# Finding the routed token sets of a two-layer transformer kernel: a bitwise search with prefix sums in place of a rank for every token

## The chip, the cores and the metric

The kernel runs on one core of a Trainium2 chip. The metric is the time of one execution on the device in microseconds (us). The core has a matrix engine (TensorE, PE in the rows), VectorE (DVE), ScalarE (ACT), GpSimd (POOL) and SyncE (SP), which issues transfers. Each engine runs its own instructions in order, and semaphores tie the engines together. A name with a q (DVEq, PEq) is the engine's sequencer: it waits for a semaphore there.

## The reference, cut to what matters

Two adaLN blocks over x of 2 x 2048 x 256. Everything up to the last sub-layer is the same in both kernels. The last sub-layer is a local attention over windows of 128 tokens for all tokens ("light"), and beside it a full attention ("heavy") among tokens that a router picks: 256 queries and 512 keys for each of the two sequences.

```python
def coor_descent(s, k):
    def body(_, ab):                       # 50 times
        a = EPS * (logk - logsumexp((s + b) / EPS, axis=-1, keepdims=True))
        b = -relu(s + a)
        return (a, b)
    ...
    return exp((s + a + b) / EPS)

def route(x, routing_token, num_tokens):
    s = einsum('bnd,d->bn', x, routing_token)
    scores = coor_descent(s, min(num_tokens * FETCH_K, x.shape[1]))
    sel_scores, sel_idx = top_k(scores, num_tokens)
    ...

light_out = light_local_attn(x, gamma_light, wq_light, wkv_light, wo_light)
scores_q,  idx_q  = route(x, q_routing_token, 256)
scores_kv, idx_kv = route(x, kv_routing_token, 512)
heavy = heavy_attn(x[idx_q], x[idx_kv], ...)
return light_out + zeros.at[idx_q].set(heavy)
```

The order within a picked set does not matter: keys are summed over, and each query row is written back by its own index. Equal scores go to the lower token index.

## The kernel before

Phases follow each other with a meeting of all engines in between: modulation, mix, two feed-forward and projection phases, attention, route scores (`rts`), light (`lgt`) and heavy (`hvy`). The change is all in the light phase (`phase_light`, from 2191 to 2743 us of the trace) and in the class `Descent` that it uses.

The light phase cuts the tokens into 8 chunks of 512, and each chunk into 4 windows of 128. `pe_chunk`, `act_chunk` and `dve_chunk` write the same sequence out for three engines. In a window TensorE turns the softmax rows (L2018), makes the scores of the next window (L1961), multiplies by the values (L2037) and by the output weights (L2053). Between these it makes the projections of the next chunk (L1919, L1931), which `share` spreads over the windows: the first window has the two transposes of the input and two query units, the last has four value units. One chunk needs 12 units of projection. Their results go through four PSUM slots (`pu`), which ScalarE empties. ScalarE also takes the exponentials (L1971, eight with a sum each), after it has emptied the value product (L2091). VectorE takes the row maxima (L1979), normalises (L2162, L2163) and adds the result onto x (L2150, L2152).

The router's 50 descent steps run beside this: `AHEAD` of them ahead of the first chunk, then three in each window of the first four chunks, which are a hardware loop (`Fori`). A step is a partial sum on VectorE (L1769), a product with a matrix of ones on TensorE (L1774) that adds over the partitions, a logarithm on ScalarE (L1777), five small dependent VectorE operations (L1788 to L1781) and an exponential (L1764). All four problems (two sequences, queries and keys: R4 = 4 rows of 2048 scores, held as 128 x 4 x 16) go through one step together.

After the loop the scores are final. The last four chunks are written out, and each ranks one of the four rows: 16 broadcasting transposes lay all 2048 scores of that row out in each partition (`pe_row`, L1819, and `act_row`, L1827), and `dve_rank` compares each of the 16 columns of scores with all 2048 (L1837 and L1839, whose two widths add up to 2048) and counts ties of the own 128 (L1841). VectorE's order puts two of these 16 steps between maximum and normalisation of each window and two after it. `scatter_rows` on GpSimd then writes each token's row to its rank in DRAM, 16 indirect transfers for one row, with all ranks out of range dropped. The set of the last chunk is scattered in the heavy phase, and that phase's SyncE loads the sets (`hvy_X`).

A `Chain.link` ends an operation with a semaphore on which the next VectorE operation waits.

## Time and profile before

| | us |
|---|---|
| median of three runs (2872.33 to 2878.38) | 2875.17 |
| the profiled execution's own time | 2878.16 |
| its span, first to last instruction | 2876.4 |
| light phase, four looped chunks | 2234 to 2479 |
| light phase, four ranking chunks | 2479 to 2743 |
| heavy phase | 2743 to 2876.4 |

Over the span TensorE is busy for 81%, VectorE for 64%, ScalarE for 47% and GpSimd for 7%. These shares mix stages with different limits; the light phase has to be read window by window. Each number is the time of one engine in one profiled execution. Time in which an engine stands idle costs something only where another one waits for it in turn.

### The profile page before, as it was taken

To read this page: it belongs to the slowest core of one execution; us is meant where nothing else is said; L and a number is where in the kernel's file an instruction comes from. 1 tells how busy PE (TensorE), PEld (TensorE's weight loads), DVE (VectorE), ACT (ScalarE), POOL (GpSimd) and SP (SyncE) were. 2 spreads that over 40 slices of the span, in tenths; PEclk is the share of its full clock that TensorE was granted. 3 is DMA by queue.
4 is the path that set the end of the run, shared out by engine and by line. 5 is a ranking of instruction groups with operands and counts; after the bars stand their busy time and mean duration, and the time that the engine had idled before them with its cause. 6 is when DMAs were issued, how large, how long until landed. Compare 5 with 4: busy or idle time off the path is not lost. (4 is left out here: it accounts for less than half of the span.)

```text
span 2876.4 us, 47882 instructions
## 1 busy us (share of the span) xinstructions
PE 2320.7 (81%) x14351; PEld 1260.2 (44%) x14351; DVE 1838.8 (64%) x4007; ACT 1356.1 (47%) x2976; POOL 190.7 (7%) x339
## 2 busy tenths in 40 slices
PE   5669999857898856999999999999544888787568
PEld 2335565544556421334334444343332555554335
DVE  4788886532222447788788878886384444699933
ACT  2345555423331530666666666667422455544334
POOL 0011110000000000000000000000000000022220
PEclk7889999988999975999999999999877889988779
DMA  3000000010000132111110110100100000000010
GB/s 114 12 22 15 15 8 15 8 37 15 0 0 0 66 113 69 34 35 27 33 35 24 27 36 23 35 2 2 39 0 30 8 9 8 8 12 12 16 37 8
DMA packets 82157, 72.71 MB, mean 25 GB/s; under 512 B 21398, under 2 KB 79311, under 8 KB 81910
## 3 DMA queue, kind: packets, MB, share of 16 engines
q1 hardware_dynamic: 74998, 65.80, 7.7%
q0 software_dynamic: 3648, 2.15, 0.4%
q8 instruction: 118, 1.93, 0.3%
q10 hardware_dynamic: 3264, 1.77, 0.2%
q14 instruction: 129, 1.06, 0.1%
HBM read 50.05 MB, written 25.79 MB: 26 GB/s over the span
## 5 line engine op out<-in xcount | busy, mean ns | idle before, releaser
L1388 DVE TENSOR_REDUCE att_mx<-att_MX 128x1 f32<-128x512 f32 (+3 forms) x1280 | 704.9, 604 | 143.6 <-DVEq L1386 114.6
L1375 ACT ACTIVATE att_Pr<-att_ST 128x512 f32<-128x512 f32 (+3 forms) x1280 | 581.3, 541 | 299.4 <-ACTq L1374 278.5
L1257 PE MATMUL att_MX<-att_K,att_Q 48*128 48x512 bf16 (+3 forms) x1280 | 346.1, 362 | 78.1 <-PEq L1256 67.8
L1281 PE MATMUL att_ST<-att_Q,att_K 51*128 51x512 bf16 (+7 forms) x2560 | 339.6, 349 | 9.1 <-PEq L1279 7.7
L1301 PE MATMUL att_OV<-att_Pr,att_Vg 128*32 128x512 f32 (+3 forms) x2560 | 303.0, 545 | 0.1
L1257 PEld LDWEIGHTS att_MX<-att_K,att_Q 48*128 48x128 bf16 x1280 | 99.6, 94 | 392.4 <-issue 373.4
L1281 PEld LDWEIGHTS att_ST<-att_Q,att_K 51*128 51x128 bf16 (+1 forms) x2560 | 140.4, 94 | 92.8 <-issue 45.5
L500 PE MATMUL mix_pF<-mix_xm,cmw_Wfk 128*128 128x512 f32 x256 | 121.3, 626 | 19.7 <-DVE mix_xm L735 10.2
L926 PE MATMUL ffn_pF<-ffn_fT,ffn_w1T 128*128 128x512 f32 x256 | 117.7, 617 | 17.8 <-PEq L924 17.8
L965 DVE TENSOR_TENSOR ffn_o<-ffn_pO,ffn_b 128x256 f32<-128x256 f32 x32 | 13.6, 425 | 164.9 <-DVEq L964 164.9
L518 PE MATMUL mix_pO<-cmw_Wfv,mix_kf 128*128 128x256 f32 x512 | 112.1, 380 | 2.5 <-ACT mix_sg L571 2.5
L1971 ACT ACTIVATE lgt_Pr<-lgt_pS,lgt_mx 128x128 f32<-128x128 f32 x256 | 90.2, 379 | 49.8 <-ACTq L1969 49.8
L942 PE MATMUL ffn_pO<-ffn_w2T,ffn_g 128*128 128x256 f32 x512 | 111.7, 379 | 0.0
L518 PEld LDWEIGHTS mix_pO<-cmw_Wfv,mix_kf 128*128 128x128 f32 x512 | 96.7, 190 | 16.7 <-ACT mix_sg L571 3.4
L942 PEld LDWEIGHTS ffn_pO<-ffn_w2T,ffn_g 128*128 128x128 f32 x512 | 96.8, 190 | 13.3 <-issue 0.5
L479 PE MATMUL mix_pK<-mix_hT,mix_Wb 128*128 128x512 f32 x192 | 100.1, 603 | 0.0
L1645 PE MATMUL rts_pA<-rts_Wo,rts_aT 128*128 128x256 f32 x128 | 47.5, 551 | 62.7 <-PEq L1641 62.7
L562 ACT ACTIVATE mix_kf<-mix_pF 128x512 f32<-128x512 f32 x64 | 37.5, 595 | 128.3 <-PE mix_pF L500 128.3
L1931 PE MATMUL lgt_pu<-lgt_xT,lgw_Wq 128*128 128x512 f32 x128 | 75.5, 746 | 27.1 <-PEq L1923 27.1
L1265 PE MATMUL att_MX<-att_above,att_pick 64*128 64x128 bf16 x1024 | 95.9, 224 | 0.0
L500 PEld LDWEIGHTS mix_pF<-mix_xm,cmw_Wfk 128*128 128x128 f32 x256 | 50.6, 201 | 83.9 <-issue 57.6
L1839 DVE TENSOR_SCALAR_CACHE_REDUCE lgt_junk<-lgt_R,lgt_score 128x2048 bf16<-128x2048 f32 (+7 forms) x64 | 85.9, 1342 | 0.5
(312 smaller groups left out, 3764.7 us busy)
## 6 DMA issues: line engine op xcount, KB each, us to landing
qk_pieces<-qkv_piece SPq DMA_DIRECT2D x48, 256.0 KB, 2.6
att_Q<-qk_pieces SPq DMA_DIRECT2D x384, 32.0 KB, 1.8
att_K<-qk_pieces SPq DMA_DIRECT2D x336, 32.0 KB, 1.8
mix_xin<-in_x SPq DMA_DIRECT2D x8, 512.0 KB
mix_xres<-in_x SPq DMA_DIRECT2D x8, 512.0 KB, 3.7
out<-x SPq DMA_DIRECT2D x8, 512.0 KB, 3.0
mod_wmod<-in_L_wmod SPq DMA_DIRECT2D x2, 1536.0 KB, 10.3
ffw_w<-in_w SPq DMA_DIRECT2D x2, 1024.0 KB, 7.1
```

What stands on the lines that cost most here:

```text
L479: mm = pe.matmul(pK[:, o], W[shift][n][:, q, o * P:(o + 1) * P], hT[:, s, q, 1 - shift:CH + 1 - shift], start=(q == shift == 0), stop=(q = ...
L500: mm = pe.matmul(pF[:, o % 2], Wfk[:, q, o * P:(o + 1) * P], xm[:, 0, q], start=(q == 0), stop=(q == KD - 1))
L518: mm = pe.matmul(pA[:, j], kf[:, q, j * P:(j + 1) * P], Wfv[:, q], start=(q == 0), stop=(q == KH - 1))
L926: mm = pe.matmul(pF[:, m % 4], w1T[:, k, m * P:(m + 1) * P], fT[:, s, k], start=(k == 0), stop=(k == KD - 1))
L942: mm = pe.matmul(pO[:, j % 2, 0:D], g[:, s, k, j * P:(j + 1) * P], w2T[:, k], start=(k == 0), stop=(k == KH - 1))
L1257: mm = pe.matmul(MX[:, (u[0] + half) % 3, 0:cols], Q[k, 0, mxg[1], c, p, rr * P:(rr + 1) * P], K[k, 0, mxg[1], w, p, 0:cols], start=True, ...
L1265: mm = pe.matmul(MX[:, (u[0] + half) % 3, rr * P:(rr + 1) * P], pick[k, part], above2[k, part], start=False, stop=(part == 1))
L1281: mm = pe.matmul(ST[:, 2 * p + half, r0:], K[k, part, eg[1], n // CT, p, n % CT * P:(n % CT + 1) * P], Q[k, part, eg[1], c, p, r0:], start ...
L1301: mm = pe.matmul(OV[32 * h:32 * h + 32, r0:], Vg[:, eg[1], n, h], Pr[:, e % 2, h, r0:], start=(e == HEADS_AT[c]), stop=(e == ENDS[c]), til ...
L1375: act.activation(Pr[:, e % 2, 2 * half + p, r0:], ST[:, 2 * p + half, r0:], ACT.Exp).then_inc(p_ready, 1)
L1388: return dve.tensor_reduce(mx[:, c % 2, half, p, rr, w:w + 1], MX[:, (u[0] - 1) % 3, 0:cols], AX.X, ALU.max)
L1971: last = act.activation(Pr[:, w % 2, h], pS[:, w % 2, h], ACT.Exp, bias=mx[:, w % 2, h:h + 1], accum_out=den[:, w % 2, h:h + 1])
```

## The change

Ranks of all tokens are no longer counted. The change looks instead for the value of the score at place 256 (or 512) of each row, from the top bits down, three bits in a round, for all four rows at once. In a round `dve_count` puts the eight possible next digits behind the bits found so far (`cand`), compares the scores with all eight (`over`, 128 x 4 x 8 x 16) and sums the 16 columns of a partition (`here`). `pe_count` adds over the partitions with the matrix of ones, `act_count` copies the 32 totals, and `dve_step_down` keeps the largest candidate that still has enough scores at or above it (`best`). Ten rounds fix 30 bits. Round 10 takes the scores above and those equal to the value, and sums the equal ones in token order (a triangular matrix on TensorE for the partitions, a scan on VectorE for the columns) so that only as many ties are kept as are needed. Round 11 sums the chosen tokens in the same way, which gives each its place; the others get a place out of range (`FAR`).

All twelve rounds stand in the first chunk after the loop, three in a window, in the places of the descent steps. The other three chunks have neither rounds nor ranks. GpSimd scatters set 0 after the input copy of chunk 6, and sets 2, 1 and 3 after that of chunk 7. The digits 0 to 7 come by a transfer at the start of the light phase, and VectorE makes the table of shifted digits there.

```diff
@@ -1547,6 +1547,9 @@
 R4 = 2 * B
 FETCH = 9.0 / 8.0
 ITERS = 50
+BITS, DIGITS = 30, 8
+ROUNDS = BITS // 3
+FAR = 8192.0
...
+        self.tri = r.sb("tri", [P, P])
+        self.digit = r.sb("digit", [P, DIGITS])
...
     def dve_start(self, dve, c, bank):
         dve.memset(self.ones[:], 1.0)
-        dve.memset(self.cnt[:], 0.0)
+        dve.memset(self.best[:], 0.0)
+        dve.memset(self.go_on[:], 1.0)
+        dve.wait_ge(self.digit_in, 16)
+        for r in range(ROUNDS):
+            dve.tensor_scalar(self.tried[:, r], self.digit[:], float(1 << (BITS - 3 * (r + 1))), None, ALU.mult)
+        dve.drain()
+        dve.memset(self.go_on[:, :, 0:1], 0.0)
...
-        dve.sem_inc(self.scores_final, 1)
...
-    def pe_row(self, pe, bank, n, q):
-        for j in range(CT):
-            mm = pe.transpose(bank[:, j * P:(j + 1) * P], self.score[:, n, q * CT + j:q * CT + j + 1].broadcast_to([P, P]),
-                              self.ident[:])
-        return mm
-
-    def act_row(self, act, bank, n, q):
-        if q == 0:
-            act.wait_ge(self.r_free, 1)
-            act.sem_inc(self.r_free, -1)
-        return act.activation(self.R[:, n % 2, q * CH:(q + 1) * CH], bank, ACT.Copy)
-
-    def dve_rank(self, dve, n, j):
-
-        Rn, sj = self.R[:, n % 2], self.score[:, n, j:j + 1]
-        if j == 0:
-            dve.wait_ge(self.r_ready, 1)
-            dve.sem_inc(self.r_ready, -1)
-        dve.drain()
-        if j:
-            dve.tensor_scalar(self.junk[:, 0:j * P], Rn[:, 0:j * P], sj, 0.0, ALU.is_ge, ALU.add,
-                              accum_out=self.cnt[:, n, j, 0:1])
-        dve.tensor_scalar(self.junk[:, j * P:T], Rn[:, j * P:T], sj, 0.0, ALU.is_gt, ALU.add,
-                          accum_out=self.cnt[:, n, j, 1:2])
-        dve.scalar_tensor_tensor(self.tie[:], Rn[:, j * P:(j + 1) * P], sj, self.lower[:],
-                                 ALU.is_equal, ALU.mult, accum_out=self.cnt[:, n, j, 2:3])
-        if j == TT - 1:
-            dve.drain().then_inc(self.r_free, 1)
-            dve.tensor_reduce(self.rank[:, n], self.cnt[:, n], AX.X, ALU.add)
-            dve.drain()
-            dve.tensor_copy(self.idx[:, n], self.rank[:, n]).then_inc(self.idx_ready, 1)
+    def dve_count(self, dve, c, r):
+
+        score = self.score[:]
+        if r < ROUNDS:
+            c.link(dve.tensor_tensor(self.cand[:].bitcast(I32), self.best[:].bitcast(I32).broadcast_to([P, R4, DIGITS]),
+                                     self.tried[:, r].unsqueeze(1).broadcast_to([P, R4, DIGITS]), ALU.bitwise_or))
+            c.link(dve.tensor_tensor(self.over[:], score.unsqueeze(2).broadcast_to([P, R4, DIGITS, TT]),
+                                     self.cand[:].unsqueeze(3).broadcast_to([P, R4, DIGITS, TT]), ALU.is_ge))
+            dve.tensor_reduce(self.here[:], self.over[:], AX.X, ALU.add).then_inc(self.count_ready, 1)
+        elif r == ROUNDS:
+            best = self.best[:].broadcast_to([P, R4, TT])
+            dve.tensor_tensor(self.gt[:], score, best, ALU.is_gt)
+            dve.tensor_tensor(self.eq[:], score, best, ALU.is_equal)
+            dve.drain().then_inc(self.count_ready, 1)
+
+    def pe_count(self, pe, bank, r):
+        pe.wait_ge(self.count_ready, r + 1)
+        if r < ROUNDS:
+            return pe.matmul(bank[:, 0:R4 * DIGITS], self.ones[:], flat(self.here[:]), start=True, stop=True)
+        if r == ROUNDS:
+            pe.wait_ge(self.consts, 2)
+            pe.matmul(bank[:, 2 * R4 * TT:3 * R4 * TT], self.ones[:], flat(self.gt[:]), start=True, stop=True)
+        pe.matmul(bank[:, 0:R4 * TT], self.tri[:], flat(self.eq[:]), start=True, stop=True)
+        return pe.matmul(bank[:, R4 * TT:2 * R4 * TT], self.ones[:], flat(self.eq[:]), start=True, stop=True)
+
+    def act_count(self, act, bank, r):
+        n = R4 * DIGITS if r < ROUNDS else (3 if r == ROUNDS else 2) * R4 * TT
+        act.activation(self.tot[:].rearrange("p a r t -> p (a r t)")[:, 0:n], bank[:, 0:n], ACT.Copy).then_inc(self.tot_ready, 1)
+
+    def dve_step_down(self, dve, c, r):
+
+        dve.wait_ge(self.tot_ready, r + 1)
+        sizes = ((0, NQ), (1, NKV))
+        if r < ROUNDS:
+            tot = self.tot[:].rearrange("p a r t -> p (a r t)")[:, 0:R4 * DIGITS].rearrange("p (r d) -> p r d", r=R4)
+            for n, size in sizes:
+                rows = slice(n * B, (n + 1) * B)
+                last = dve.scalar_tensor_tensor(self.cand[:, rows], tot[:, rows], float(size), self.cand[:, rows], ALU.is_ge, ALU.mult)
+            c.link(last)
+            c.link(dve.tensor_reduce(self.best[:, :, 0], self.cand[:], AX.X, ALU.max))
+            return
+        inside, columns, over = self.tot[:, 0], self.tot[:, 1], self.tot[:, 2]
+        if r == ROUNDS:
+            dve.tensor_reduce(self.above[:], over, AX.X, ALU.add)
+        c.link(dve.tensor_tensor_scan(flat(self.inc[:]), flat(self.go_on[:]), flat(columns), 0.0, ALU.mult, ALU.add))
+        c.link(dve.tensor_tensor(self.inc[:], self.inc[:], columns, ALU.subtract))
+        c.link(dve.tensor_tensor(self.inc[:], self.inc[:], inside, ALU.add))
+        if r == ROUNDS:
+            c.link(dve.tensor_tensor(self.inc[:], self.inc[:], self.above[:].unsqueeze(2).broadcast_to([P, R4, TT]), ALU.add))
+            for n, size in sizes:
+                rows = slice(n * B, (n + 1) * B)
+                last = dve.scalar_tensor_tensor(self.eq[:, rows], self.inc[:, rows], float(size), self.eq[:, rows], ALU.is_lt, ALU.mult)
+            c.link(last)
+            dve.tensor_tensor(self.eq[:], self.eq[:], self.gt[:], ALU.add)
+            dve.drain().then_inc(self.count_ready, 1)
+        else:
+            c.link(dve.scalar_tensor_tensor(self.inc[:], self.eq[:], -FAR, self.inc[:], ALU.mult, ALU.add))
+            dve.tensor_scalar(self.idx[:], self.inc[:], FAR, None, ALU.add)
+            dve.drain().then_inc(self.idx_ready, 1)
...
-    pool.wait_ge(S["idx_ready"], n + 1)
+    pool.wait_ge(S["idx_ready"], 1)
...
-        def dve_chunk(dve, c, s, i, nxt, descend, ranks=None):
+        def dve_chunk(dve, c, s, i, nxt, descend, select=False):
             for w in range(CT):
                 if descend:
                     rt.dve_sum(dve)
+                if select:
+                    rt.dve_count(dve, c, PER * w)
                 if w < CT - 1 or nxt:
                     dve_max(dve, c, (w + 1) % CT)
-                if descend:
-                    rt.dve_step(dve, c)
-                    rt.dve_sum(dve)
-                if ranks is not None:
-                    for j in range(2):
-                        rt.dve_rank(dve, ranks, w * CT + j)
-                if w < CT - 1 or nxt:
-                    dve_normalise(dve, c, (w + 1) % CT)
-                if descend:
-                    rt.dve_step(dve, c)
-                    rt.dve_sum(dve)
-                if ranks is not None:
-                    for j in range(2, CT):
-                        rt.dve_rank(dve, ranks, w * CT + j)
+                for k in range(1, PER):
+                    if descend:
+                        rt.dve_step(dve, c)
+                        rt.dve_sum(dve)
+                    if select:
+                        rt.dve_step_down(dve, c, PER * w + k - 1)
+                        rt.dve_count(dve, c, PER * w + k)
+                    if k == 1 and (w < CT - 1 or nxt):
+                        dve_normalise(dve, c, (w + 1) % CT)
...
-                    if n >= B * UP + 2:
-                        scatter_rows(pool, S, n - B * UP - 2)
-                scatter_rows(pool, S, 2)
+                    if n == B * NC - 2:
+                        scatter_rows(pool, S, 0)
+                for n in (2, 1, 3):
+                    scatter_rows(pool, S, n)
...
+                sp.dma_start(rt.digit[:], ins["iota"][0:DIGITS].partition_broadcast(P)).then_inc(rt.digit_in, 16)
...
-                pe.wait_ge(rt.scores_final, 1)
-                for q in range(CT):
-                    pe_row(pe, q, 0, q)
                 for n in range(R4):
-                    pe_chunk(pe, n % 2, n < R4 - 1, n < R4 - 1, False, n + 1 if n < R4 - 1 else None)
+                    pe_chunk(pe, n % 2, n < R4 - 1, n < R4 - 1, False, n == 0)
...
-                scatter_rows(pool, S, R4 - 1)
```

Three places in the order of the engines. First VectorE, from the end of the scores to the second maximum of the first chunk after the loop; before:

```order
1174 L1799 TENSOR_SCALAR lgt_w<-lgt_t 128x64
1175 L1804 TENSOR_SCALAR lgt_e<-lgt_score 128x64
1176 L1806 TENSOR_TENSOR xn<-lgt_score,lgt_e 128x32 x2
1177 L1979 TENSOR_REDUCE lgt_mx<-lgt_pS 128x8
1178 L1980 TENSOR_SCALAR lgt_mx<-lgt_mx 128x8
1179 L1839 TENSOR_SCALAR lgt_junk,lgt_cnt<-lgt_R,lgt_score 128x2048
1180 L1841 SCALAR_TENSOR_TENSOR lgt_tie,lgt_cnt<-lgt_R,lgt_score,lgt_lower 128x128
1181 L1837 TENSOR_SCALAR lgt_junk,lgt_cnt<-lgt_R,lgt_score 128x128
1182 L1839 TENSOR_SCALAR lgt_junk,lgt_cnt<-lgt_R,lgt_score 128x1920
1183 L1841 SCALAR_TENSOR_TENSOR lgt_tie,lgt_cnt<-lgt_R,lgt_score,lgt_lower 128x128
1184 L2162 RECIPROCAL lgt_den<-lgt_den 128x8
1185 L2163 TENSOR_TENSOR lgt_Pr<-lgt_Pr,lgt_den 128x1024
```

and with the change:

```order
1179 L1822 TENSOR_TENSOR xn<-lgt_score,lgt_e 128x32 x2
1180 L1835 TENSOR_TENSOR lgt_cand<-lgt_best,lgt_tried 128x32
1181 L1837 TENSOR_TENSOR lgt_over<-lgt_score,lgt_cand 128x512
1182 L1839 TENSOR_REDUCE lgt_here<-lgt_over 128x32
1183 L2021 TENSOR_REDUCE lgt_mx<-lgt_pS 128x8
1184 L2022 TENSOR_SCALAR lgt_mx<-lgt_mx 128x8
1185 L1868 SCALAR_TENSOR_TENSOR lgt_cand<-lgt_tot,lgt_cand 128x16 x2
1186 L1870 TENSOR_REDUCE lgt_best<-lgt_cand 128x4
1187 L1835 TENSOR_TENSOR lgt_cand<-lgt_best,lgt_tried 128x32
1188 L1837 TENSOR_TENSOR lgt_over<-lgt_score,lgt_cand 128x512
1189 L1839 TENSOR_REDUCE lgt_here<-lgt_over 128x32
1190 L2213 RECIPROCAL lgt_den<-lgt_den 128x8
```

A count of round 0 now stands ahead of the first maximum, and one step down with the next count stands where two rank steps stood.

Second TensorE, the first window after the loop; before:

```order
1361 L1819 MATMUL lgt_pu<-ident,lgt_score 128x128 x16
1362 L2018 MATMUL lgt_pu<-ident,lgt_Pr 128x128 x8
1363 L1961 MATMUL lgt_pS<-hT 128x128 x8
1364 L2037 MATMUL lgt_pu<-lgt_PT,lgt_v 64x128 x8
1365 L1919 MATMUL lgt_pu<-ident,lgt_xc 128x128 x8
1366 L2053 MATMUL lgt_pu<-lgw_Wo,lgt_OT 128x256 x4
1367 L1931 MATMUL lgt_pu<-lgt_xT,lgw_Wq 128x512 x4
1368 L1819 MATMUL lgt_pu<-ident,lgt_score 128x128 x4
```

and with the change:

```order
1361 L2058 MATMUL lgt_pu<-ident,lgt_Pr 128x128 x8
1362 L2003 MATMUL lgt_pS<-hT 128x128 x8
1363 L1849 MATMUL lgt_pu<-lgt_here,lgt_ones 128x32
1364 L2080 MATMUL lgt_pu<-lgt_PT,lgt_v 64x128 x8
1365 L1961 MATMUL lgt_pu<-ident,lgt_xc 128x128 x8
1366 L1849 MATMUL lgt_pu<-lgt_here,lgt_ones 128x32
1367 L2099 MATMUL lgt_pu<-lgw_Wo,lgt_OT 128x256 x4
1368 L1973 MATMUL lgt_pu<-lgt_xT,lgw_Wq 128x512 x4
1369 L1849 MATMUL lgt_pu<-lgt_here,lgt_ones 128x32
```

The 16 broadcasting transposes ahead of the chunk are gone, and three sums stand in the window, the first of them ahead of the value product.

Third VectorE at the start of the light phase, up to the first maximum of the route scores, with the change:

```order
945 L1756 MEMSET lgt_ones 128x128
946 L1757 MEMSET lgt_best 128x4
947 L1758 MEMSET lgt_go_on 128x64
948 L1761 TENSOR_SCALAR lgt_tried<-lgt_digit 128x8 x10
949 L1763 MEMSET lgt_go_on 128x4
950 L1765 MEMSET lgt_lk 128x2 x2
951 L1766 MEMSET lgt_nu 128x68
952 L1767 TENSOR_REDUCE lgt_m4<-s4 128x4
```

Before, two memsets (`ones`, `cnt`), those of `lk` and that of `nu` stood ahead of that maximum; the ten table operations wait for the transfer of the digits.

## Rows read from the trace of the kernel before

**Rows 1.** Windows: busy us (instructions) of each engine, granted clock, DMA share, GB/s.

```profile
2418.50:2479.00 60.50, 50.61 (x272) 31.80 (x272) 29.19 (x96) 31.75 (x118) 1.04 (x1) 0.92 0.03 9
...
2546.40:2610.20 63.80, 49.77 (x264) 31.81 (x264) 58.64 (x121) 29.96 (x99) 18.16 (x17) 0.87 0.05 14
2610.20:2674.10 63.90, 48.17 (x265) 30.65 (x265) 58.85 (x121) 30.58 (x99) 16.13 (x16) 0.89 0.05 14
2674.10:2743.00 68.90, 27.24 (x176) 21.64 (x176) 62.79 (x132) 17.50 (x65) 16.11 (x16) 0.66 0.05 16
2743.00:2876.40 133.40, 104.05 (x600) 62.81 (x600) 40.53 (x86) 61.64 (x144) 22.41 (x20) 0.91 0.10 25
```

**Rows 2.** Groups by line: VectorE, 2546.4 to 2610.2; busy us, mean ns, idle before.

```profile
L1839 DVE TENSOR_SCALAR_CACHE_REDUCE lgt_junk<-lgt_R,lgt_score 128x256 bf16<-128x256 f32 (+15 forms) x16 | 21.5, 1342 | 0.1
L1837 DVE TENSOR_SCALAR_CACHE_REDUCE lgt_junk<-lgt_R,lgt_score 128x1792 bf16<-128x1792 f32 (+14 forms) x16 | 21.3, 1329 | 1.6
```

**Rows 3.** Groups by line, same stretch, TensorE.

```profile
L1931 PE MATMUL lgt_pu<-lgt_xT,lgw_Wq 128*128 128x512 f32 x16 | 10.3, 800 | 8.1 <-PEq L1923 8.1
```

**Rows 4.** Timeline (start us, us, engine, line) of TensorE in one ranking window.

```profile
2567.41 1.04 PE L2018 MATMUL lgt_pu<-ident,lgt_Pr 128*128 128x128 f32 x8
...
2570.10 1.09 PE L2037 MATMUL lgt_pu<-lgt_PT,lgt_v 128*64 128x128 f32 x16 [0.55 <-PEq L2031]
...
2578.10 0.60 PE L1819 MATMUL lgt_pu<-ident,lgt_score 128*128 128x128 f32 x4
```

**Rows 5.** Timeline: one descent round in the looped chunks.

```profile
2374.26 0.35 PE L1774 MATMUL lgt_pu<-lgt_es,lgt_ones 128*128 128x4 f32 x2
...
2375.49 0.17 DVE L1788 TENSOR_TENSOR lgt_ln<-lgt_ln,lgt_nu 128x4 f32<-128x4 f32 x1 [0.35 <-DVEq L1786]
...
2376.11 0.23 DVE L1790 TENSOR_TENSOR lgt_t<-lgt_s,lgt_a 128x68 f32<-128x68 f32 x1
...
2377.61 0.22 DVE L1769 TENSOR_REDUCE lgt_es<-lgt_e 128x4 f32<-128x64 f32 x1 [0.52 <-DVEq L1768]
2377.76 1.23 DVE L1979 TENSOR_REDUCE lgt_mx<-lgt_pS 128x8 f32<-128x1024 f32 x1
...
2377.98 0.36 PE L1774 MATMUL lgt_pu<-lgt_es,lgt_ones 128*128 128x4 f32 x2 [1.26 <-PEq L1773]
```

**Rows 6.** Timeline: from the last descent sum into the first ranking chunk.

```profile
2478.50 0.28 PE L1774 MATMUL lgt_pu<-lgt_es,lgt_ones 128*128 128x4 f32 x2
...
2482.87 0.32 DVE L1806 TENSOR_TENSOR xn<-lgt_score,lgt_e 128x32 f32<-128x32 f32 x2
...
2486.02 1.91 PE L2018 MATMUL lgt_pu<-ident,lgt_Pr 128*128 128x128 f32 x8
...
2488.96 1.09 PE L2037 MATMUL lgt_pu<-lgt_PT,lgt_v 128*64 128x128 f32 x16
...
2495.90 3.67 PE L1931 MATMUL lgt_pu<-lgt_xT,lgw_Wq 128*128 128x512 f32 x8 [3.00 <-PEq L1923]
```

**Rows 7.** Timeline of TensorE: last chunk and the first heavy matmul.

```profile
2690.57 1.94 PE L2018 MATMUL lgt_pu<-ident,lgt_Pr 128*128 128x128 f32 x8 [10.40 <-PEq L2016]
2692.43 2.08 PE L1961 MATMUL lgt_pS<-hT 64*128 64x128 f32 x16
...
2727.90 3.75 PE L2053 MATMUL lgt_pu<-lgw_Wo,lgt_OT 128*128 128x256 f32 x8 [0.87 <-PEq L2051]
2748.50 1.51 PE L2346 MATMUL hvy_pu<-ident,hvy_X 128*128 128x128 f32 x6 [16.85 <-DMA hvy_X<-routed_rows]
```

**Rows 8.** Groups by line, 2546.4 to 2610.2, ScalarE: the exponentials.

```profile
L1971 ACT ACTIVATE lgt_Pr<-lgt_pS,lgt_mx 128x128 f32<-128x128 f32 x32 | 11.3, 379 | 12.3 <-ACTq L1969 12.3
```

**Rows 9.** Timeline: the start of the light phase.

```profile
2191.73 1.76 SPq L2189 DMA_DIRECT2D lgt_tok<-in_iota  x4
...
2192.39 0.16 DVE L1750 TENSOR_REDUCE lgt_m<-s 128x4 f32<-128x64 f32 x1
...
2195.20 2.17 POOL L2180 TENSOR_SCALAR xn<-lgt_tok 128x4 f32<-128x4 f32 x8 [0.95 <-DMA lgt_tok<-in_iota]
```

70 lines of the change are left out of this document (42 added, 28 removed).

## The prediction, as it was put on record

> **What bounds the kernel now.** I read the stretches of the light phase first, then the groups of one ranking chunk, then the timelines. In the looped chunks TensorE is busy for 50.6 of 60.5 us and VectorE for 29.2: TensorE leads, with pauses. In the ranking chunks it turns round: VectorE is busy for 58.6 and 58.9 of 63.8 and 63.9 us, and in the last chunk for 62.8 of 68.9, while TensorE has only 27.2 us of work there [rows 1]. What fills VectorE are the two wide comparisons, 21.5 + 21.3 us in one chunk [rows 2]. TensorE shows the result as waits: 8.1 us in one chunk ahead of a query unit [rows 3], since the exponentials and then the emptied inputs come late. So the last three chunks are bound by the ranks. The first ranking chunk, from 2486.0 to 2546.4 [rows 1, 6], takes no longer than a looped one.
>
> **Part 1, start of the light phase.** The first SyncE instruction is now the transfer of the digits, and VectorE waits for it ahead of everything that the first matmul needs. The nearest row is the index transfer: four of them are issued from 2191.73 in 1.76 us, so the last goes out near 2193.1, and GpSimd sees them at 2195.20, about 2 us later [rows 9]. The digits thus arrive near 2194.0. Ten operations of 8 elements follow (about 0.1 us each; one of 4 elements takes 0.17 us by itself, and independent ones overlap [rows 5]), then a drain and small memsets: 1.6 us. The first maximum moves from 2192.39 to about 2195.6. All behind it moves along, since TensorE has nothing else: **+3.2 us** (ends +2.0 and +4.5). The Trainium skill (DMA: Bandwidth & Descriptors, Rules for kernel authors) says to issue a transfer early, compute, and wait late; the change waits at once. By that rule only the small operations, about 1.2 us, would be left of this term.
>
> **Part 2, from the loop into chunk 4.** Before, TensorE waits for the final scores and then makes 16 transposes; its value product starts at 2488.96, 10.5 us behind the last sum [rows 6]. Now the turning of the softmax rows and the scores come first, and the first count is late next. VectorE ends its score work at 2483.2 [rows 6]. A dependent operation costs its length and about 0.15 us; a length is about 0.16 us and 1.04 us per 1024 elements (0.17, 0.23 and 1.23 us for 4, 68 and 1024 elements [rows 5]). So candidates 0.34, comparison of 512 elements 0.84, sum 0.69: 1.9 us. TensorE's count goes at 2485.2, and the value product at 2485.7: **-3.3 us**.
>
> **Part 3, the twelve rounds in chunk 4.** A descent round takes 3.7 us from sum to sum (2374.26 to 2377.98), 2.3 of them from VectorE's first operation to the end of its sum, and TensorE waits 1.26 us at its end [rows 5]. The new round on VectorE: two selections 0.42, maximum 0.34, then 0.34 + 0.84 + 0.69: 2.63 us, so 0.3 more, and there is no exponential on ScalarE in it. Of the twelve sums of a looped chunk about six were waited for (the one in each window ahead of the value product, one more in the first and third): 6 x 0.3 = 1.8 us, less the one already in part 2. Rounds 10 and 11 have five matmuls of 64 columns in place of two small ones, some 0.8 us more; their longer VectorE chains (about 2.8 and 2.0 us) stand beside the four value units and the next chunk's first window. A looped chunk from value product to the next turning of rows takes 57.3 us (60.5 and some 0.5 to the next turning, less the 3.7 up to the sum ahead of the value product [rows 1, 5]), so chunk 4 ends its stretch at 2485.7 + 57.3 + 1.5 + 0.8 + 0.3 = 2545.6, against 2546.4 [rows 1]. Parts 2 and 3 together: **-0.8 us** (ends -4 and +5). What is queued behind the waits: on TensorE the value product and hence the exponentials; on VectorE the maximum, 0.3 us later.
>
> **Part 4, chunks 5 and 6.** Nothing of the router is left. TensorE then sets the pace. One window in the trace shows it undisturbed: from 2567.41 to 2578.10, 10.7 us, with only 0.55 us of waiting [rows 4]. The third is the same. The last has a value unit more (1.9 us for one unit, half of the 3.67 us of two [rows 6]): 12.6. The first must wait for its own inputs, which ScalarE empties behind the exponentials; chunk 4 shows this as 3.00 us with VectorE still near its own pace [rows 6]. I take 2.5: 12.8. With 0.9 us for the PSUM slots at the chunk's end: 47.8 us. Granted clock adds to it: in the loop it is 0.92 with TensorE busy [rows 1], and I take 2 us a chunk. Chunk 5: 50.3 (round 11 delays its first maximum by 0.5), chunk 6: 49.8. Savings 63.8 - 50.3 = **-13.5** and 63.9 - 49.8 = **-14.1 us**. The ends of each are 47 us and 57 us; the latter is a looped chunk's 60.5 less only some 4 us for the sum matmuls, with all waits kept. GpSimd is no cover that fails: 16 issues take about 20 us of its time (16.1 us busy [rows 1]), set 0 delays the copy for chunk 7 as before, and 48 more issues end some 60 us later, before the light phase does.
>
> **Part 5, chunk 7.** There is no projection left, so the chain through one window counts: turning and scores 2.7 us to the value product [rows 4], the product 1.1, emptying it 0.6, exponentials 2.9 (11.3 us for four windows [rows 8] and the first wait), reciprocal and normalisation 1.7 (1.23 us for 1024 elements [rows 5]): 9.1 us. At the low clock turning takes 1.94 us in place of 1.04 and scores 2.08 in place of 1.16 [rows 4, 7]: 11.1 us. I take one window at 9.1, two at 11.1, and 10.5 for the last (its output product is 2 to 3.75 us [rows 7]): 42 us, against some 68 of the stretch's 68.9 now [rows 1], the rest being the way into the heavy phase: **-26 us** (ends 36 us and 46 us). The skill (TensorE: Matmul & The Clock Gate, HAM oscillation) says that pauses of TensorE bring the throttle back; the 1.94 us behind a pause of 10.40 us agrees [rows 7]. By it alone every window would start at the low clock, and the chunk would take 44.
>
> **Part 6, heavy phase.** Its first matmul waits for the load of sets 0 and 2 [rows 7], which are complete either way. Set 3 is now there before, but its work was beside projections that kept TensorE busy. TensorE starts cold as before. I take 0 (ends -3 and +2).
>
> **Sum.** 3.2 - 0.8 - 13.5 - 14.1 - 26 = -51.2 us. The profiled execution took 2878.16 us, 1.8 more than its span: 2827.0. It lies 3.0 us above the median of the three runs, so the forecast is **2824 us**.
>
> **Rivals.** *A, the waits stay.* Chunks 5 and 6 keep a looped chunk's pauses and take 57 us each. For it: the loop's chunk is 60.5 us long and only 50.6 of it busy [rows 1]. Against it: the 10.7 us window [rows 4]. The time is 2824 + 6.7 + 7.2 = 2838. *B, dearer rounds.* A round's counts with two broadcast operands take twice the row's price, 1.4 us more in each of ten rounds, and ScalarE's copy is queued behind units: chunk 4 is 14 us longer, 2838 as well. For it: in these rounds nothing of VectorE may be late, since six of twelve were already waited for. *C, TensorE stays at the high clock* through chunks 5 to 7, since its pauses shrink from up to 10.4 us [rows 7] to some 3: 2 x 2 + 6 us less, 2814. *D, slower than before.* The one mechanism with enough weight is the round trip of B at a far higher price: comparison and sum of 512 elements cost not 0.69 us but over 2.8 us each, so that each of twelve rounds holds TensorE for 4.3 us more and eats all of the 51 us. From there on the kernel is slower; at 3.5 us each it would be some 2885. The rows of broadcast operands in this trace (the 1024 elements of the normalisation take 1.23 us) speak against it. That the change does not do what it says is excluded for the ranks by the order of VectorE, which has none left.
>
> **How the numbers follow.** Forecast 0.62, A 0.16, B 0.10, C 0.09, D 0.02, and 0.01 for no difference. The forecast's own ends, added as independent, give 2812 to 2837; with A, B and C the range is 2809 to 2842. A measurement of this kernel can tell about 0.2%, 6 us, from no change. Faster by more: 0.96; within: 0.02; slower: 0.02.
>
> **What would show it.** Right: the first turning of rows within 1.5 us behind the last descent sum; VectorE busy for under 20 us in chunks 5 and 6; three intervals of 60, 50 and 50 us between the chunks' starts and some 42 to the end of the light phase; the heavy phase as long as now. Wrong: chunk 4 above 66 us (B), chunks 5 and 6 above 55 (A), chunk 7 under 38 with a granted clock over 0.9 (C), or the first light matmul later by anything but 2 to 4.5 us.

## The result, and the profile after

The changed kernel took **2809.78 us** (median of four runs, 2802.61 to 2812.65), the kernel before beside it 2876.78 us (2872.33 to 2880.04). The ratio is **0.9764**, with a 95% interval of 0.974 to 0.9789: some 67 us faster. Against the 2875.17 us of the start that is 2807 us, 17 us below the forecast of 2824 and 2 us below the low end of the range. The profiled execution of the changed kernel took 2812.24 us, and its span is 2810.4 us against 2876.4, so the profile shows 66 of them.

Windows of the changed kernel, chunk by chunk in the first four rows and the heavy phase in the last; the columns are those of [rows 1], which the rows answer to:

```profile
2482.90:2542.40 59.50, 47.98 (x278) 31.55 (x278) 37.76 (x103) 30.23 (x108) 1.04 (x1) 0.97 0.03 10
2542.40:2587.20 44.80, 41.58 (x249) 26.83 (x250) 15.86 (x29) 27.49 (x94) 32.82 (x32) 1.00 0.11 33
2587.20:2634.40 47.20, 43.39 (x249) 27.30 (x248) 14.72 (x24) 27.97 (x94) 35.29 (x34) 0.96 0.10 30
2634.40:2683.80 49.40, 25.74 (x177) 20.07 (x176) 11.70 (x21) 17.67 (x65) 0.00 (x0) 0.75 0.15 46
2683.80:2810.40 126.60, 104.20 (x600) 62.72 (x600) 40.44 (x86) 61.57 (x144) 6.82 (x4) 0.92 0.05 7
```

VectorE falls from 58.6 and 58.9 us in chunks 5 and 6 to 15.9 and 14.7. TensorE is now busy for 41.6 of 44.8 and 43.4 of 47.2 us, so it sets the pace there. GpSimd's scatters (32.8 and 35.3 us) lie beside it. In chunk 7 nobody is full: its time is that of the chain through a window. Its row reaches up to the first heavy matmul.

The difference of 66.0 us, stage by stage, from the timelines of both profiled executions:

| stretch | before | after | difference |
|---|---|---|---|
| first instruction to the light phase's first transfer | 2191.73 | 2195.82 | +4.1 |
| that transfer to the first descent sum | 38.53 | 39.58 | +1.0 |
| first to last descent sum (loop) | 248.24 | 246.34 | -1.9 |
| last sum to chunk 5's turning of rows | 67.93 | 60.70 | -7.2 |
| chunk 5 | 63.81 | 44.74 | -19.1 |
| chunk 6 | 63.86 | 47.25 | -16.6 |
| chunk 7, to the last addition onto x | 67.8 | 41.2 | -26.6 |
| last addition to the first heavy matmul | 6.6 | 8.2 | +1.6 |
| from there to the end | 127.9 | 126.6 | -1.3 |

The first row is work that the change doesn't touch. In the eleven profiles below, with the same code up to there, the light phase's first transfer came between 2187.5 and 2196.7 us, so the 4.1 us are chance. The same holds for a few microseconds of the loop, whose four chunks together took 241 to 251 us over the profiles of the changed kernel and its variants (243.6 and 242.7 us in the two profiles of the changed kernel itself).

Timeline of the changed kernel, start of the light phase (start us, us, engine, line), which answers to [rows 9]:

```profile
2195.82 0.34 SPq L2240 DMA_DIRECT2D lgt_digit<-in_iota  x1
...
2196.20 1.86 SPq L2242 DMA_DIRECT2D lgt_tok<-in_iota  x4
...
2198.36 0.83 DVE L1761 TENSOR_SCALAR lgt_tried<-lgt_digit 128x8 int32<-128x8 f32 x10 [2.08 <-DMA lgt_digit<-in_iota]
...
2199.43 0.17 DVE L1767 TENSOR_REDUCE lgt_m<-s 128x4 f32<-128x64 f32 x1
...
2202.01 1.94 PE L1961 MATMUL lgt_pu<-ident,lgt_xc 128*128 128x128 f32 x8 [0.66 <-PEq L1959]
```

VectorE waits 2.08 us for the digits and makes the table in 0.83 us. The router's maximum (L1767) starts 3.6 us behind the first transfer, against 0.7 before. The first input transposes come 6.2 us behind it, against 3.8: 2.4 us later, where the prediction had 3.2. At the first descent sum only 1.0 us of it is left (second row of the table).

Timeline, from the last descent sum through the first counts of chunk 4, which answers to [rows 5, 6]:

```profile
2481.74 0.36 PE L1791 MATMUL lgt_pu<-lgt_es,lgt_ones 128*128 128x4 f32 x2
...
2482.91 1.06 PE L2058 MATMUL lgt_pu<-ident,lgt_Pr 128*128 128x128 f32 x8 [0.81 <-PEq L2056]
...
2486.52 0.69 DVE L1837 TENSOR_TENSOR lgt_over<-lgt_score,lgt_cand 128x512 f32<-128x512 f32 x1
2487.36 0.69 DVE L1839 TENSOR_REDUCE lgt_here<-lgt_over 128x32 f32<-128x512 f32 x1
...
2488.10 0.48 PE L1849 MATMUL lgt_pu<-lgt_here,lgt_ones 128*128 128x32 f32 x2 [3.03 <-DVE lgt_here L1839]
...
2488.54 1.97 PE L2080 MATMUL lgt_pu<-lgt_PT,lgt_v 128*64 128x128 f32 x16
...
2496.34 3.67 PE L1973 MATMUL lgt_pu<-lgt_xT,lgw_Wq 128*128 128x512 f32 x8 [2.07 <-PEq L1965]
...
2500.02 0.41 PE L1849 MATMUL lgt_pu<-lgt_here,lgt_ones 128*128 128x32 f32 x2
...
2503.76 0.41 PE L1849 MATMUL lgt_pu<-lgt_here,lgt_ones 128*128 128x32 f32 x2 [1.33 <-DVE lgt_here L1839]
```

The turning of rows stands 1.2 us behind the last sum in place of 7.5, and the value product 6.8 us in place of 10.5 [rows 6]. The comparison of 512 elements with two broadcast operands takes 0.69 us, and so does the sum. A whole round takes 3.74 us from count to count, where a descent round took 3.72 [rows 5], and TensorE waits 1.33 us at its end in place of 1.26.

Timeline of TensorE in chunk 5, from the first window's wait over an undisturbed window, and the same wait of chunk 6:

```profile
2551.50 3.67 PE L1973 MATMUL lgt_pu<-lgt_xT,lgw_Wq 128*128 128x512 f32 x8 [2.99 <-PEq L1965]
2555.01 1.04 PE L2058 MATMUL lgt_pu<-ident,lgt_Pr 128*128 128x128 f32 x8
2555.98 1.16 PE L2003 MATMUL lgt_pS<-hT 64*128 64x128 f32 x16
2557.07 1.09 PE L2080 MATMUL lgt_pu<-lgt_PT,lgt_v 128*64 128x128 f32 x16
2558.09 3.70 PE L1973 MATMUL lgt_pu<-lgt_xT,lgw_Wq 128*128 128x512 f32 x8
2561.63 1.89 PE L2099 MATMUL lgt_pu<-lgw_Wo,lgt_OT 128*128 128x256 f32 x8
2563.36 1.88 PE L1973 MATMUL lgt_pu<-lgt_xT,lgw_Wkv 128*128 128x512 f32 x4
2565.08 1.04 PE L2058 MATMUL lgt_pu<-ident,lgt_Pr 128*128 128x128 f32 x8
...
2597.06 5.37 PE L1973 MATMUL lgt_pu<-lgt_xT,lgw_Wq 128*128 128x512 f32 x8 [2.99 <-PEq L1965]
```

The wait of 8.09 us [rows 3] is down to 2.99. A middle window takes 10.07 us (2555.01 to 2565.08) and holds no wait at all. The four windows of chunk 5 take 12.57, 10.07, 10.06 and 12.04 us. In chunk 6 only the first differs, with 15.08: behind the same pause its query units take 5.37 us in place of 3.67, since the clock has fallen. That is 1.7 of the 2.5 us; another 0.6 are two short waits (0.43 and 0.20 us) ahead of them.

Timeline of TensorE in chunk 7, which answers to [rows 7]:

```profile
2643.99 1.06 PE L2058 MATMUL lgt_pu<-ident,lgt_Pr 128*128 128x128 f32 x8 [2.94 <-PEq L2056]
2644.98 1.81 PE L2003 MATMUL lgt_pS<-hT 64*128 64x128 f32 x16
2646.72 1.97 PE L2080 MATMUL lgt_pu<-lgt_PT,lgt_v 128*64 128x128 f32 x16
2649.58 1.96 PE L2099 MATMUL lgt_pu<-lgw_Wo,lgt_OT 128*128 128x256 f32 x8 [0.88 <-PEq L2097]
2654.48 1.06 PE L2058 MATMUL lgt_pu<-ident,lgt_Pr 128*128 128x128 f32 x8 [2.94 <-PEq L2056]
...
2683.82 1.51 PE L2393 MATMUL hvy_pu<-ident,hvy_X 128*128 128x128 f32 x6 [9.91 <-DMA hvy_X<-routed_rows]
```

The pause ahead of a turning is 2.94 us, where it was 10.40. The turning itself still runs at the high clock (1.06 us), but scores and value product behind it take 1.81 and 1.97 us in place of 1.16 and 1.09.

### The profile page after: what moved, and what is told of

It reads as the page before. It is cut to its first block and busy times, and to the rows that moved or that the text cites. A ratio compares the mean times of both kernels' runs of the same rounds, so it can differ in the third digit from the quotient of the medians.

```text
span 2810.4 us, 47470 instructions
## 1 busy us (share of the span) xinstructions
PE 2295.2 (82%) x14317; PEld 1240.1 (44%) x14317; DVE 1683.8 (60%) x3710; ACT 1347.5 (48%) x2972; POOL 192.7 (7%) x339
## 5 line engine op out<-in xcount | busy, mean ns | idle before, releaser
L518 PEld LDWEIGHTS mix_pO<-cmw_Wfv,mix_kf 128*128 128x128 f32 x512 | 96.7, 190 | 16.7 <-ACT mix_sg L571 3.4
L926 PEld LDWEIGHTS ffn_pF<-ffn_fT,ffn_w1T 128*128 128x128 f32 x256 | 50.1, 198 | 81.3 <-issue 81.0
L1289 PE MATMUL att_ST<-att_below,att_pick 64*128 64x128 bf16 x1024 | 81.8, 215 | 0.0
```

What stands on the lines that cost most here:

```text
L518: mm = pe.matmul(pA[:, j], kf[:, q, j * P:(j + 1) * P], Wfv[:, q], start=(q == 0), stop=(q == KH - 1))
L926: mm = pe.matmul(pF[:, m % 4], w1T[:, k, m * P:(m + 1) * P], fT[:, s, k], start=(k == 0), stop=(k == KD - 1))
```

## The experiments

All ran beside the kernel before; ratios are to that. The times of a chunk are from its first turning of rows to that of the next, and for chunk 7 to the first heavy matmul, in the profiled execution. For the changed kernel these are 59.5, 44.7, 47.3 and 49.4 us.

### What the rounds cost

The changed kernel without them: its three engines skip every round, and four fixed sets are scattered.

```diff
-                if select:
-                    pe_count(pe, u, PER * w + 0)
-                    u += 1
...
-                    act_count(act, u, PER * w + 0)
...
-                    rt.dve_count(dve, c, PER * w)
...
-                        rt.dve_step_down(dve, c, PER * w + k - 1)
-                        rt.dve_count(dve, c, PER * w + k)
```

> The kernel with the change, but with none of the twelve rounds in chunk 4: the routed sets are the first 256 and 512 tokens, copied from the token numbers, so the selection is left out of the computation. Theory P (a round costs what a descent step costs, since TensorE waits for about half of them): chunk 4 falls from 59.5 us to 47 to 49, the time by 10 to 12 us to about 2798. Rival H (the rounds are hidden beside the attention, and the gain beyond the forecast comes from that): chunk 4 stays above 56 us, the time falls by less than 4 us. Either way the granted clock in chunk 4 should be 0.97 or more.

Measured: 2797.2 us (2794.93 to 2800.08), ratio 0.9726 (0.971 to 0.9742). Chunk 4 took 48.3 us in place of 59.5:

```profile
2482.60:2530.90 48.30, 43.27 (x248) 27.39 (x249) 17.01 (x37) 27.56 (x95) 1.04 (x1) 0.96 0.03 11
```

The twelve rounds thus cost 11 us of chunk 4 and some 12 us of the time, though VectorE is far from full (37.8 of 59.5 us). They are round trips between two engines, and TensorE waits for two of the three in a window (1.33 and 0.91 us in the middle windows).

The second run asks how near the edge they are: comparison and sum are done twice in each of the ten counting rounds, the second on the result of the first.

```diff
+            c.link(dve.tensor_reduce(self.here[:], self.over[:], AX.X, ALU.add))
+            c.link(dve.tensor_tensor(self.over[:], score.unsqueeze(2).broadcast_to([P, R4, DIGITS, TT]),
+                                     self.cand[:].unsqueeze(3).broadcast_to([P, R4, DIGITS, TT]), ALU.is_ge))
             dve.tensor_reduce(self.here[:], self.over[:], AX.X, ALU.add).then_inc(self.count_ready, 1)
```

> The kernel with the change, each of the ten rounds compares and sums twice, 0.69 + 0.69 us and two links of 0.15: 1.7 us more on VectorE in each round. Theory P: the two or three rounds of a window that TensorE already waits for (1.33 and 0.91 us) pass it on in full, the middle one in part: 10 to 15 us more, about 2822. Rival H: under 3 us more.

Measured: 2824.57 us (2817.16 to 2826.63), ratio 0.982 (0.9802 to 0.9838), 14 us over the changed kernel in its five-round comparison (2810.91). Window and three rows of the timeline of chunk 4:

```profile
2481.20:2556.70 75.50, 54.59 (x278) 34.85 (x278) 51.85 (x123) 30.79 (x108) 1.04 (x1) 0.86 0.03 9
```

```profile
2501.78 0.41 PE L1852 MATMUL lgt_pu<-lgt_here,lgt_ones 128*128 128x32 f32 x2 [1.68 <-DVE lgt_here L1842]
...
2507.20 0.64 PE L1852 MATMUL lgt_pu<-lgt_here,lgt_ones 128*128 128x32 f32 x2 [3.01 <-DVE lgt_here L1842]
...
2509.67 5.45 PE L1976 MATMUL lgt_pu<-lgt_xT,lgw_Wq 128*128 128x512 f32 x8
```

Chunk 4 grows by 16.0 us. Two operations with their start take 1.67 us (two of 0.69, each 0.83 or 0.84 behind the one before), so ten rounds bring 16.7 us on VectorE. That the two numbers are so close is in part luck, for the 16.0 us have two parts. TensorE's idle time in the chunk grows from 11.5 to 20.9 us, which is 9.4: the third count (2501.78) now waits 1.68 us where it waited for nothing, and the fourth (2507.20) 3.01 in place of 1.33, but the middle counts of the second and third window still wait for nothing, behind the projection units. And TensorE's busy time grows by 6.6 us, from 48.0 to 54.6, for the same 278 matmuls, since the granted clock falls from 0.97 to 0.86 (eight matmuls of a query pair at 5.45 us, where they took 3.70). So the waited-for rounds have no cover left and the middle ones still have some, and over a third of the price comes through the clock. Removing all rounds gave back only 11 us of some 45 that twelve round trips last, since the window's own work takes the place; making each of ten dearer by 1.67 us cost 16.

### What the ranks cost

In the kernel before, all comparisons of the ranks run over half their columns (the 16 transposes, copies and the ties stay), and fixed sets are scattered.

```diff
-            dve.tensor_scalar(self.junk[:, 0:j * P], Rn[:, 0:j * P], sj, 0.0, ALU.is_ge, ALU.add,
+            dve.tensor_scalar(self.junk[:, 0:j * P // 2], Rn[:, 0:j * P // 2], sj, 0.0, ALU.is_ge, ALU.add,
...
-        dve.tensor_scalar(self.junk[:, j * P:T], Rn[:, j * P:T], sj, 0.0, ALU.is_gt, ALU.add,
+        dve.tensor_scalar(self.junk[:, j * P:(j * P + T) // 2], Rn[:, j * P:(j * P + T) // 2], sj, 0.0, ALU.is_gt, ALU.add,
```

> The kernel before, with both wide comparisons of each rank step at half their width and the routed sets again the first 256 and 512 tokens, so the ranks are not those of the reference. VectorE has 21 us less work in each ranking chunk. Theory P (VectorE is the bound only above some 48 us a chunk, then TensorE takes over, and its clock rises as its waits go): chunks 5 and 6 fall from 63.8 to 49 to 52 us with a granted clock of 0.95 or more, chunk 7 to 42 to 48; the time to 2815 to 2830. Rival L (the time follows VectorE's work in proportion, the clock stays near 0.88): chunks 5 and 6 at 54 to 57 us, the time near 2844.

Measured: 2811.43 us (2807.2 to 2815.37), ratio 0.9773 (0.9757 to 0.9789). Windows of its four ranking chunks:

```profile
2481.80:2534.00 52.20, 47.60 (x266) 30.52 (x265) 39.48 (x111) 30.42 (x100) 1.04 (x1) 0.91 0.00 1
2534.00:2582.80 48.80, 43.74 (x264) 28.45 (x265) 41.51 (x121) 30.21 (x99) 18.07 (x17) 1.00 0.06 18
2582.80:2633.70 50.90, 45.52 (x264) 29.11 (x265) 42.52 (x125) 30.25 (x99) 16.41 (x16) 0.97 0.06 17
2633.70:2685.80 52.10, 25.15 (x176) 19.59 (x177) 40.35 (x125) 17.79 (x65) 19.55 (x19) 0.77 0.17 51
```

Then over 8 columns only:

```diff
-            dve.tensor_scalar(self.junk[:, 0:j * P], Rn[:, 0:j * P], sj, 0.0, ALU.is_ge, ALU.add,
+            dve.tensor_scalar(self.junk[:, 0:8], Rn[:, 0:8], sj, 0.0, ALU.is_ge, ALU.add,
...
-        dve.tensor_scalar(self.junk[:, j * P:T], Rn[:, j * P:T], sj, 0.0, ALU.is_gt, ALU.add,
+        dve.tensor_scalar(self.junk[:, j * P:j * P + 8], Rn[:, j * P:j * P + 8], sj, 0.0, ALU.is_gt, ALU.add,
```

> The kernel before, with both wide comparisons of each rank step at 8 columns and the routed sets the first 256 and 512 tokens, so the ranks are not those of the reference. VectorE has another 21 us less in each ranking chunk than with half the width (which gave 52.2, 48.8 and 50.9 us for chunks 4 to 6). Theory P (the gain of the change is the first half of VectorE's work; below some 40 us a chunk TensorE alone sets the pace): chunks 4 to 6 within 2 us of the half-width run, the time 2805 to 2815. Rival L (each us of VectorE still counts): chunks near 40 us, the time under 2790.

Measured: 2810.43 us (2808.25 to 2815.81), ratio 0.9776 (0.976 to 0.9792); chunks of 50.3, 48.7, 50.4 and 47.2 us. VectorE has some 25 us of work in each of the first three.

Half the comparisons already give all that can be had from taking them away: at 41.5 us of VectorE TensorE is busy for 43.7 of 48.8 us, and a further 17 us less on VectorE changes nothing in the total. So as large a gain as that of the change is had with VectorE no longer setting the end of the four chunks, whatever takes its work away; how cheap the search is did not decide it. The kernel with thin ranks pays four times for the transposes (48.7 us against 44.7 and 46.4 in two profiles of chunk 5) and has no rounds (50.3 against 59.5 in chunk 4). The two come to the same time by different ways.

### The start of the light phase

The table of digits is made behind the first descent operations instead of ahead of them.

```diff
-        dve.wait_ge(self.digit_in, 16)
-        for r in range(ROUNDS):
-            dve.tensor_scalar(self.tried[:, r], self.digit[:], float(1 << (BITS - 3 * (r + 1))), None, ALU.mult)
...
         self.dve_weights(dve)
+        dve.wait_ge(self.digit_in, 16)
+        for r in range(ROUNDS):
+            dve.tensor_scalar(self.tried[:, r], self.digit[:], float(1 << (BITS - 3 * (r + 1))), None, ALU.mult)
+        dve.drain()
```

> The kernel with the change, but VectorE waits for the digits and makes the table behind the first weights of the descent, where it otherwise idles for over 20 us. Theory P: the first light transposes start 3.8 us behind the first SyncE transfer as in the kernel before, not 6.2 us; the time falls by 2.4 us or by less, as the phase of the clock decides. Rival S (the start is held by the input copy or by the weights, not by the table): no difference of the start.

Measured: 2812.25 us (2808.72 to 2814.69), ratio 0.978 (0.9764 to 0.9796). Its start:

```profile
2191.69 0.34 SPq L2241 DMA_DIRECT2D lgt_digit<-in_iota  x1
...
2195.45 0.84 DVE L1775 TENSOR_SCALAR lgt_tried<-lgt_digit 128x8 int32<-128x8 f32 x10
...
2195.51 1.94 PE L1962 MATMUL lgt_pu<-ident,lgt_xc 128*128 128x128 f32 x8 [0.66 <-PEq L1960]
```

The first transposes are back at 3.8 us behind the first transfer and the first chunk starts 40.9 us behind it in place of 43.5. The table still takes 0.84 us and now waits for nothing. The time doesn't move, though: in this profile the four looped chunks took 250.8 us, against 243.6 and 242.7 in the two profiles of the changed kernel, and the 2.6 us were gone. TensorE was busy for 205.6 us of them against 195.3 in the first of the two, for the same matmuls, so the loss is one of the clock. The same edit in the assembled version below had 241.2 us there, so this is no fixed answer of the loop; what decides it stays open. The cost of the wait is shown at its place, and that taking it away is worth anything in the end is not.

### The wait of the first window

ScalarE empties the two input transposes ahead of the window's exponentials.

```diff
+                if more and w == 0:
+                    for kind, j in share[w][0]:
+                        act_unit(act, u, 1 - s, kind, j)
+                        u += 1
                 if w < CT - 1 or nxt:
                     act_exp(act, (w + 1) % CT)
-                if more:
+                if more and w:
                     for kind, j in share[w][0]:
```

> The kernel with the change, but in the first window of each chunk ScalarE empties the two input transposes ahead of the eight exponentials, not behind them (only ScalarE's order moves). Theory P (TensorE's own pace bounds the light phase now, and the 2.0 to 3.0 us ahead of the first query unit are its largest wait, in seven chunks): that wait goes, chunks 5 and 6 fall from 44.7 to 47.3 us to 42 to 44, the looped ones by about 2, the time by 14 to 20 us to some 2793. Rival E (the exponentials are then the late thing, since they start 1.8 us later): the wait moves to the turning of the rows of the second window, under 4 us gained.

Measured: 2805.21 us (2803.53 to 2808.24), ratio 0.9756 (0.9739 to 0.9772). Timeline of TensorE in its chunk 5:

```profile
2548.81 3.64 PE L1973 MATMUL lgt_pu<-lgt_xT,lgw_Wq 128*128 128x512 f32 x8
2553.76 1.07 PE L2058 MATMUL lgt_pu<-ident,lgt_Pr 128*128 128x128 f32 x8 [1.31 <-PEq L2056]
```

Chunks 5 and 6 came to 43.1 and 43.9 us with a granted clock of 1.00: the wait of 2.99 us is gone and 1.31 us of it stands ahead of the next turning. In the loop and in chunk 4 nothing was gained (chunk 4 took 62.1, with a granted clock of 0.89): there the third sum is waited for anyway, by the round, and the pause moved to it (in chunk 4 a wait of 2.33 us, where there was none, for one of 2.07). All told the kernel is some 5 us faster than the changed one. The expected 14 to 20 us had counted the saved pause in the looped chunks as well. A wait that has another right behind it is not worth its length.

The other way to use that pause is two matmuls without use in it:

```diff
                 if (kind, j) == ("q", 0):
+                    for _ in range(2):
+                        pe.matmul(out, Wq[:, 0, 0:P], Wkv[:, 0, 0:HID], start=True, stop=True)
                     pe.wait_ge(evac["xT"], 2)
```

> The kernel with the change, with two idle matmuls of 512 columns (1.8 us at 2.4 GHz) into the slot of the first query unit ahead of its wait of 2 to 3 us. They compute nothing that is used. Theory P (pauses of TensorE let the granted clock fall, and query units at 5.37 us in place of 3.67 are what that costs): granted clock 0.98 or more in chunks 4 to 6 and 0.95 in the loop, such long units gone, 5 to 12 us gained. Rival F (the clock falls by something other than pauses, or the extra work holds up the query units): no gain or up to 6 us lost.

Measured: 2809.98 us (2806.39 to 2812.51), ratio 0.9771 (0.9754 to 0.9787). Chunk 6 took 45.6 us at 1.00 in place of 47.3 at 0.96, so its slow query units are gone. But chunk 6 also took 45.3 us without the rounds and 45.6 in the next run, both at 1.00 and with nothing in that pause, so this is not shown to come from the fill. The looped chunks took 62.5, 60.7, 64.3 and 58.8 us, and chunk 4 took 60.3. All told there is no gain.

### The clock of the last chunk

Three matmuls without use ahead of the turning in windows 1 to 3 of chunk 7.

```diff
                     if half == 0:
+                        if not more and w:
+                            for _ in range(3):
+                                pe.matmul(pu[:, u % 4], Wq[:, 0, 0:P], Wkv[:, 0, 0:HID], start=True, stop=True)
                         pe.wait_ge(p_ready, 1)
```

> The kernel with the change, with three idle matmuls of 512 columns ahead of the turning of rows in windows 1 to 3 of chunk 7, where TensorE stands idle for 2.94 us. Theory P (the pauses bring the 1.2 GHz level, which costs scores and value product 0.9 us each): granted clock in chunk 7 from 0.75 to over 0.9, its windows from 10.5 to 9.6 us, 3 to 4 us less in chunk 7. Rival F: the fill runs at 1.2 GHz itself, takes 5.5 us in place of 2.8 and delays each window by 1 to 3 us.

Measured: 2801.3 us (2795.23 to 2803.83), ratio 0.9747 (0.9731 to 0.9763). The window up to the first heavy matmul, and the timeline of TensorE:

```profile
2626.00:2668.60 42.60, 27.42 (x195) 18.87 (x194) 11.71 (x21) 17.66 (x65) 0.00 (x0) 0.94 0.15 48
```

```profile
2641.39 2.74 PE L2057 MATMUL lgt_pu<-lgw_Wkv,lgw_Wq 128*128 128x512 f32 x6
2644.49 1.06 PE L2061 MATMUL lgt_pu<-ident,lgt_Pr 128*128 128x128 f32 x8 [0.37 <-PEq L2059]
2645.49 1.16 PE L2003 MATMUL lgt_pS<-hT 64*128 64x128 f32 x16
2646.58 1.09 PE L2083 MATMUL lgt_pu<-lgt_PT,lgt_v 128*64 128x128 f32 x16
```

Nothing of the chain was shortened, yet scores and product take 1.16 and 1.09 us again, a window takes 8.97 us (2644.49 to 2653.46) in place of 10.5, and the granted clock is 0.94 in place of 0.75. The stretch is 6.8 us shorter, 0.9 of them on the way into the heavy phase. The low clock thus costs this chunk some 6 us, more than I had expected, and the kernel is 8.5 us faster than the changed one (9.6 against its second measurement). The fill both shortens the pause and gives TensorE more to do; which of the two holds the clock up, the run doesn't tell apart.

### The way into the heavy phase

The loads of set 1 wait for those of set 0, in case four transfers side by side delay the first one.

```diff
                 for b in range(B):
+                    if b:
+                        sp.wait_ge(x_in[0], 32)
                     for n, (lo, hi) in ((b, (0, TQ)), (B + b, (TQ, NG))):
```

> The kernel with the change, but SyncE issues the heavy phase's loads of the second sequence only when those of the first have landed. Theory P (the four loads at once share the transfer engines, so the first matmul of the heavy phase starts 8.2 us behind the last add, 6.6 us before the change): the gap falls back by about 1 us, which the trace shows and the time does not. Rival G (the gap is the meeting of the engines and the store): no difference.

Measured: 2808.26 us (2803.4 to 2813.88), ratio 0.9769 (0.9749 to 0.9789). From the last addition to the first heavy matmul it took 7.0 us. The other variants of the changed kernel have 6.9 to 7.6, and the changed kernel itself 8.2 and 7.6 in its two profiles, so it shows nothing. Where the 1.6 us of that stretch come from stays open.

### The pieces together

The late table, the early copies in chunks 5 and 6 only, and the three matmuls of chunk 7.

```diff
+                ahead = more and w == 0 and not descend and not select
+                if ahead:
+                    for kind, j in share[w][0]:
+                        act_unit(act, u, 1 - s, kind, j)
+                        u += 1
                 if w < CT - 1 or nxt:
                     act_exp(act, (w + 1) % CT)
-                if more:
+                if more and not ahead:
```

The other two edits are those shown above.

> The kernel with the change and three edits together: the digit table behind the first weights, the inputs emptied ahead of the exponentials in chunks 5 and 6 only (in the loop that had only moved the wait), and the idle matmuls in chunk 7. Theory P, by what each did in its own run: -2.5 us at the start, -2 us in each of chunks 5 and 6, -6 us in chunk 7, together 12 us below the kernel with the change beside it, near 2797. Rival C (the phase of the clock in the loop gives back what is won ahead of it, as it did with the late table): the start's 2.5 us go, 9 to 10 us are left.

Measured, in five rounds: 2798.87 us (2789.3 to 2802.39), ratio 0.9735 (0.9721 to 0.9749). Windows of its last four chunks:

```profile
2471.00:2531.80 60.80, 49.50 (x278) 32.19 (x279) 37.86 (x103) 30.41 (x108) 1.04 (x1) 0.94 0.03 10
2531.80:2574.90 43.10, 41.60 (x249) 26.74 (x250) 16.96 (x29) 27.38 (x94) 31.78 (x30) 1.00 0.11 34
2574.90:2618.70 43.80, 41.66 (x249) 26.61 (x248) 14.63 (x24) 28.01 (x94) 33.75 (x34) 1.00 0.11 31
2618.70:2662.90 44.20, 29.14 (x195) 19.96 (x194) 11.68 (x21) 17.70 (x65) 2.69 (x3) 0.90 0.15 47
```

> The kernel with the change once more, unaltered, beside the other two. Theory P: 2805 to 2812 us; chunks 5 and 6 again at 44.7 to 47.3 us with a granted clock of 0.96 or 1.00, chunk 4 at 59 to 61, while the four looped chunks, which the change does not touch, differ by several us from one execution to the other. Rival O (the 14 us beyond the forecast are a chance of that one profile): chunks 5 and 6 near 50 us.

Measured beside it, in five rounds: 2810.91 us (2804.76 to 2814.43), ratio 0.9772 (0.9755 to 0.9789). The chunks took 59.0, 46.4, 47.3 and 48.8 us.

The assembled version beats both kernels: it is 12 us faster than the changed kernel (2798.87 against 2810.91, intervals apart) and 2.65% faster than the kernel before. In the two profiles chunks 5 and 6 give 3.3 and 3.4 us of it, and the last stretch 4.6, while chunk 4 takes 1.8 more. The profiled execution of the assembled version was the quickest of its five (2789.3 us), and 5.1 us of its lead stand ahead of the light phase, where the code is the same, so the gain is that of the medians. The second look at the changed kernel has chunk 5 at 46.4 us (clock 0.96) where the first had 44.7 (1.00), and chunk 6 the same 47.3 both times: a single profile is good to about 2 us for such a chunk.

## Why the prediction was right or wrong

**What bounds, and the direction**: right. VectorE left the bound, TensorE took it, and the time fell. The half-width comparisons show the cause apart from the search: with VectorE at 41.5 us instead of 58.6 the chunk falls to 48.8 us.

**Part 1, start of the light phase**: right about the wait (the maximum starts 2.9 us later, where I had 3.2), wrong in that all behind it moves along. At the first transposes it is 2.4 us: a small VectorE operation between the two, 0.81 us long before, beside GpSimd's input copy, takes 0.22 now that the copy is over. At the first descent sum it is 1.0, since the first sixteen query matmuls take 8.82 us in place of 10.13: they begin slowly in both traces (the next sixteen take 7.03) and are fast sooner in the new one. The Trainium skill (DMA: Bandwidth & Descriptors, Rules for kernel authors) says to issue a transfer early, compute, and wait late. The late table did as that rule says at its place, and the kernel as a whole was no faster for it.

**Part 2, loop to chunk 4**: right. -3.7 us to the value product against -3.3, and the first turning 1.2 us behind the last sum. The first count was late next, as said, by 3.03 us.

**Part 3, the twelve rounds**: wrong by 6.0 us, and here is the first failed step. From the value product to the next turning chunk 4 took 53.9 us, where my sum had 59.9. Of this, 2.6 us are the three terms that I added for the rounds (1.5, 0.8 and 0.3), of which nothing shows: I gave each waited-for round 0.3 us more than a descent round, by adding the lengths on VectorE alone. From count to count it is 3.74 us against 3.72: the descent round's logarithm and exponential on ScalarE were in that interval too, and the new round has only a copy there. The rest is the base. "A looped chunk from value product to the next turning takes 57.3 us" was taken from a chunk in which several units ran at the low clock, against 3.67 and 3.70 us for the same eight matmuls elsewhere (timeline of TensorE, kernel before):

```profile
2429.27 5.37 PE L1931 MATMUL lgt_pu<-lgt_xT,lgw_Wq 128*128 128x512 f32 x8 [2.00 <-PEq L1923]
...
2439.70 5.40 PE L1931 MATMUL lgt_pu<-lgt_xT,lgw_Wq 128*128 128x512 f32 x8
```

The last looped chunk of the changed kernel, at a granted clock of 0.97, takes 54.6 us over the same stretch (2428.32 to 2482.91), 2.7 less. Chunk 4, also at 0.97, has no unit of 5.4 us and is another 0.7 shorter.

**Part 4, chunks 5 and 6**: right that VectorE is out and that some 2.5 us of waiting (2.99) stay in the first window; wrong in size by 5.6 and 2.5 us, the second failed step. The undisturbed window of 10.7 us still held a wait of 0.55 us. It was for ScalarE's copy of the turned rows, which stood behind its copy of the ranks' row (L1827, 0.60 us): without ranks the window is 10.07 us long. That is 1.3 us for the two middle windows. The last window took 12.04 in place of 12.6, and neither the 0.9 us for the PSUM slots nor the 0.5 us for round 11 in chunk 5 came. The 2 us for the clock did come in chunk 6 (query units at 5.37 us), and not in chunk 5, whose clock was 1.00 in one look and 0.96 in the other. I had taken the loop's 0.92 for chunks whose pauses are fewer.

**Part 5, chunk 7**: right in the sum, 41.2 us where I had 42, with windows of 9.56, 10.49 and 10.57 us against 9.1, 11.1 and 11.1. The 10.49 has its low clock in other places than I thought: turning stays high (1.06 us), and scores and product are low (1.81 and 1.97). The Trainium skill (TensorE: Matmul & The Clock Gate, HAM oscillation) tells of a kernel whose matmuls start at the low clock behind each long wait. The trace agrees in that the low clock comes back with every window's pauses, but behind the 2.94 us the first work still runs at the high one; the matmuls without use show that filling the pauses takes most of the cost away.

**Part 6, heavy phase**: no change was predicted; the way into it took 1.6 us more and the rest 1.3 us less. From the first heavy matmul on, the two lengths lie within what the other profiles show (124.2 to 127.9 us). The way in took 6.6 us here before and 6.6 and 7.3 in the two variants with ranks, against 8.2 and 7.6 in the changed kernel and 6.9 to 7.6 in its variants, so a few tenths of it may be the change's.

**Sum.** The profile's difference is -66.0 us against -51.2. The 14.8 us between them, with all else against my terms: start -2.2 (1.0 in place of 3.2 up to the first sum), loop -1.9, parts 2 and 3 -6.4, chunk 5 -5.6, chunk 6 -2.5, chunk 7 -0.6, into and through the heavy phase +0.3, and +4.1 by chance ahead of the light phase. The terms that missed by most point the same way, and their common root is that I measured the coming work in a trace in which slow units and the bound that was to go still left their marks, and then added rounds, clock and slots on top. My low ends were too narrow as well: parts 2 and 3 had -4 us and gave -7.2, chunk 5 had 47 us and took 44.7 (46.4 in the second look). And the range treated these errors as independent, which made it narrower still on the low side.

**Rivals.** *A* fell: the pauses of the looped chunks did not come back, with 10.07 us a window. *B* fell as a forecast, since the broadcast operands cost nothing extra (0.69 us for 512 elements); its mechanism was made in the double count, and 1.67 us more in each of ten rounds costs 16 us, 6.6 of them through the clock. *C* came true by half: the clock rose to 1.00 and 0.96 in chunks 5 and 6 and stayed at 0.75 in chunk 7. Its price for the last chunk, 6 us, is what the matmuls without use then gave. *D* fell, and with it the chance of a slower kernel.

## What to carry to other kernels

When an engine at 90% of a stretch is relieved, the gain ends where the next engine begins: halving its work here gave as much as removing it, so a cheaper algorithm should be priced against "half of the old one" first. Take the length of the next bound from pieces that hold no wait at all, and subtract waits for what is being removed. A round trip between two engines that is already waited for passes on all of its growth, even where the engine that does the work is only two thirds busy, and the longer waits can cost again through the clock. A short pause that recurs ahead of TensorE's work can cost more through the clock than by itself, and work without use in it can pay; it has to be tried in the whole kernel, as the same fill in the looped chunks gave nothing.

## What the runs showed of the hardware

- The granted clock of the same code differs from one profile to the next. The same four looped chunks took 241 to 251 us together over these profiles, and the first of them from 59.9 us at 0.94 to 63.0 at 0.87, with 59.9 (0.94) and 62.6 (0.92) in the two profiles of one and the same kernel. So edits worth 2 to 3 us upstream of such a loop can't be read from the total time.
- With pauses of 2.94 and 0.88 us, once each in a window of 10.5 us, the mean granted clock was 0.75. With 2.74 us of matmuls in the longer one, which left 0.37 us of it, it was 0.94.
- On VectorE the comparison of 128 x 512 elements with both operands broadcast took 0.69 us, as long as the sum over the same elements.
- The two comparisons of a rank step, 2048 columns together, took 1342 and 1329 ns on the mean [rows 2], and with half the columns 801 and 717 ns.
